# Refill and gating schedule around the second FFN product in an eight-core hybrid layer

### What does this kernel compute?

```python
xn = layernorm(x)
# branch 1: Mamba-2
proj = rmsnorm(xn) @ in_proj_w.T                 # 2048 -> 10304: X, dt, B, C, gate
X, B, C = silu(rmsnorm(conv4(proj[X, B, C])))    # 4096 + 1024 + 1024 channels
Y = ssd_chunk_scan(X, A(dt), B, C)               # 2048 x 4096
Y = rmsnorm(Y) * silu(gate)
attn = xn + Y @ out_proj_w.T                     # 4096 -> 2048
# branch 2: FFN
a = gelu(0.1 * clip(round((xn @ W1.T) / 0.1)))   # 2048 -> 8192
ffn = a @ W2.T                                   # 8192 -> 2048
out = x + attn + ffn
```

### What was edited?

Four of the tiles move to SBUF that the scan's output staging used, so that they are free before FFN1 ends, and the buffers of FFN2 shift by up to 8 KB. Group 4 is loaded in part with groups 0 to 3 and group 5 whole before FFN1 ends; group 7 goes out right behind the store of the last activation row instead of behind the residual loads. The second W2 slab waits for group 6, and the first Y and gate loads wait for group 7. The gating items are dealt out 4 a row in rows 1 to 12 and 18 to 21, instead of 3 a row from row 0. Rows 14 and 15, and rows 30 and 31, are interleaved at a distance of one group instead of four; rows 16 and 17 stay at four. The last row of out_proj finishes its four token blocks one after the other, and VectorE waits for each block by itself.

```diff
@@ -160,10 +160,10 @@
     ystage = [V(179264 + i * 2048, 1024, BF16) for i in range(4)]
 
 
-    slots = ([*range(16, 47), 0, 1, 2, 3, *range(6, 16), *range(47, 64), 4, 5])
+    slots = [*range(16, 47), 60, 61, 62, 63, *range(0, 4), *range(6, 16), *range(47, 60), 4, 5]
 
     def place(s):
-        return 2048 * s if s < 47 else 113728 + 2048 * (s - 47)
+        return 2048 * s if s < 47 else 113728 + 2048 * (s - 47) if s < 60 else 56384 + 2048 * s
 
     tile64 = [V(place(s), 1024, BF16) for s in slots]
 
@@ -181,37 +181,42 @@
         o = place(slots[k])
         return arena[:, o:o + 2048 * n].bitcast(BF16).rearrange("p (k t) -> p k t", t=1024)
 
-    w2slab = [V(97344, 64 * 128, BF16), V(148544, 64 * 128, BF16)]
-    r2 = [V(164928 + i * 4096, 1024, F32) for i in range(3)]
-    s1h, msh = V(177216, 1024, F32), V(181312, 1024, F32)
-    yacc = V(185408, L, F32)
-    ych = [V(193600 + i * 2048, 1024, BF16) for i in range(3)]
-    gch = [V(199744, 1024, BF16), V(201792, 1024, BF16), norm_slab[:, 0:1024]]
+    w2slab = [V(97344, 64 * 128, BF16), V(140352, 64 * 128, BF16)]
+    r2 = [V(156736 + i * 4096, 1024, F32) for i in range(3)]
+    s1h, msh = V(169024, 1024, F32), V(173120, 1024, F32)
+    yacc = V(187456, L, F32)
+    ych = [V(195648 + i * 2048, 1024, BF16) for i in range(3)]
+    gch = [V(201792, 1024, BF16), V(177216, 1024, BF16), norm_slab[:, 0:1024]]
     ysq = norm_slab[:, 1024:2048]
-    woslab = [V(o, 32 * 128, BF16) for o in (193600, 97344, 105536, 148544)]
-    rch = [V(o, 2048, F32) for o in (164928, 173120, 156736)]
-    otmp = [V(181312, 512, F32), V(183360, 512, F32)]
+    woslab = [V(o, 32 * 128, BF16) for o in (195648, 97344, 105536, 140352)]
+    rch = [V(o, 2048, F32) for o in (156736, 164928, 148544)]
+    otmp = [V(173120, 512, F32), V(175168, 512, F32)]
 
 
 
     def row2(u):
         return u if u < NK else u - 2 if u < NK + 2 else u - NK - 2
 
-    def pair(r):
+    def pair(r, lag):
         order = []
-        for t in range(12):
+        for t in range(8 + lag):
             if t < 8:
                 order.append((r, t))
-            if t >= 4:
-                order.append((r + 1, t - 4))
+            if t >= lag:
+                order.append((r + 1, t - lag))
         return order
 
     def alone(r):
         return [(r, j) for j in range(8)]
 
-    order2 = ([x for u in range(14) for x in alone(u)] + pair(14) + pair(16)
-              + [x for u in range(18, 30) for x in alone(u)] + pair(30))
-    order3 = pair(0) + [x for m in range(2, NK) for x in alone(m)]
+    order2 = ([x for u in range(14) for x in alone(u)] + pair(14, 1) + pair(16, 4)
+              + [x for u in range(18, 30) for x in alone(u)] + pair(30, 1))
+    def gate_items(u):
+
+        n = 4 * (u - 1) if u < 14 else 4 * (u - 6)
+        return range(n, n + 4) if 1 <= u < 13 or 18 <= u < 22 else range(0)
+
+    order3 = pair(0, 4) + [x for m in range(2, NK - 1) for x in alone(m)]
 
     ps01 = nc.alloc_psum_tensor("ps01", [128, 1024], F32)
     pb = [ps01[:, 0:512], ps01[:, 512:1024]]
@@ -424,12 +429,13 @@
                     e.wait_ge(S[f"y_st{i}"], 16 * 16)
                 for j in range(4):
                     a_load(j, 0)
+                a_load(4, 0, runs[4][:2])
             if (m, tb) == (142, 0):
                 e.wait_ge(S["mmp"], U0 + d)
-                a_load(4, 0)
+                a_load(4, 0, runs[4][2:])
             if (m, tb) == (144, 0):
                 e.wait_ge(S["mmp"], U0 + d)
-                a_load(5, 0, runs[5][:1])
+                a_load(5, 0)
             for i in at(d, 4):
                 g, c = step(i)
                 if c % 2 == 1:
@@ -442,10 +448,10 @@
 
 
         e.wait_ge(S["mmp"], 4 * NT)
-        a_load(5, 0, runs[5][1:])
         a_load(6, 0)
         e.wait_ge(S["act"], 4 * 96)
         e.dma_start(out=a_s[63], in_=arow[1][:, :]).then_inc(S["row_st1"], 16)
+        a_load(7, 0)
 
         def x_rows(u):
             g, kk = row2(u) // 4, row2(u) % 4
@@ -477,7 +483,6 @@
         ln_rows(0)
         for u in range(3):
             x_rows(u)
-        a_load(7, 0)
         for u in range(2 * NK):
             half = u // NK
             if u in (NK - 2, 2 * NK - 2):
@@ -590,7 +595,7 @@
         ssd_done(e, S)
         for u in (*range(NK), *range(NK + 2, 2 * NK)):
             if u == 1:
-                e.wait_ge(S["mmp"], 4 * NT)
+                e.wait_ge(S["t_ld6"], 16 * len(runs[6]))
             if u >= 2:
                 e.wait_ge(S["mm2"], u - 1)
             e.dma_start(out=w2slab[u % 2][:, :], in_=w2t[row2(u)]
@@ -804,6 +809,15 @@
             if j == 7:
                 mm.then_inc(S["mm3"], 1)
 
+        m = NK - 1
+        e.wait_ge(S[f"wo_ld{m % 4}"], 16 * (m // 4 + 1))
+        e.wait_ge(S["oadd"], 4 * (m - 1))
+        for tb in range(4):
+            for k in range(32):
+                mm = e.matmul(pb[4 * ((m + 1) % 2) + tb], woslab[m % 4][:, k * 128:(k + 1) * 128],
+                              q4(tile64[2 * k + tb // 2], tb % 2), start=(k == 0), stop=(k == 31))
+            mm.then_inc(S["mm3"], 1)
+
 
     def scalar_program(e, S):
         e.dma_start(out=cpk[:, :], in_=cpack).then_inc(S["const_ld"], 16)
@@ -1008,6 +1022,7 @@
                         in_=y_s[n // 2][:, (n % 2) * 1024:(n % 2) * 1024 + 1024]
                         ).then_inc(S[f"y_ld{n % 3}"], 16)
 
+        e.wait_ge(S["t_ld7"], 16 * len(runs[7]))
         for n in range(3):
             y_load(n)
             gate_load(n)
@@ -1319,7 +1334,7 @@
             rx = r2[u % 3]
             e.tensor_tensor(rx[:, :], rx[:, :], s1h[:, :], OP.mult).then_inc(S["res"], 1)
 
-            for n in range(3 * u, min(3 * u + 3, 64)):
+            for n in gate_items(u):
                 acc = yacc[:, (n % 2) * 1024:(n % 2) * 1024 + 1024]
                 e.wait_ge(S["ysq"], n + 1)
                 if n >= 2:
@@ -1341,10 +1356,10 @@
         e.wait_ge(S["yrms"], 2)
         for m in range(NK):
             rc = rch[m % 3]
-            e.wait_ge(S["mm3"], m + 1)
             e.wait_ge(S[f"o1_ld{m % 3}"], 32 * (m // 3 + 1))
             for tb in range(4):
                 n = 4 * m + tb
+                e.wait_ge(S["mm3"], m + 1 + (tb if m == NK - 1 else 0))
                 if n >= 2:
                     e.wait_ge(S["oadd"], n - 1)
                 e.tensor_tensor(otmp[n % 2][:, :], pb[4 * ((m + 1) % 2) + tb], q4(yacc, tb),
```

### What does the profiler show before the change?

One profiled execution on the slowest core, in us unless ns is written; L12 is line 12 of the kernel. 1 busy time (PEld: TensorE's weight loads), 2 busy tenths in 40 slices (PEclk: granted clock), 3 DMA queues, 4 the chain that ended last, 5 costly groups with the idle time before them and its releaser, 6 DMA issues.

```text
span 3891.0 us, 53003 instructions; the slowest of 8 cores (3855.3 to 3891.0 us)
## 1 busy us (share of the span) xinstructions
PE 3678.6 (95%) x18888; PEld 1686.6 (43%) x18888; DVE 1867.6 (48%) x2427; ACT 1418.5 (36%) x1584; POOL 120.0 (3%) x238
## 2 busy tenths in 40 slices
PE   5799999998799999999999999799997999989999
PEld 2244444443444444444444444344443444434444
DVE  5577777773222566666666665343332331111212
ACT  3344334345455776766767765110010000000000
POOL 0000000000200000000000000000000000000000
PEclk7899999999999999999999999899998999999999
DMA  5143333234888555555555557788889885784441
GB/s 153 60 87 76 69 73 76 66 73 119 228 241 238 136 141 126 135 132 133 139 136 130 133 133 176 216 187 184 179 199 277 188 162 120 138 245 125 104 124 65
DMA packets 275522, 556.83 MB, mean 143 GB/s; under 512 B 66361, under 2 KB 132025, under 8 KB 267329
## 3 DMA queue, kind: packets, MB, share of 16 engines
q1 hardware_dynamic: 219730, 347.44, 29.1%
q0 software_dynamic: 27504, 155.46, 25.1%
q10 hardware_dynamic: 28032, 50.53, 4.2%
HBM read 535.50 MB, written 173.31 MB: 182 GB/s over the span
## 4 chain that ended last, share of the span: by engine, by line
PE 71%; DMA 16%; DVE 4%; SPq 4%; issue 2%; ACT 2%; ACTq 0%; DVEq 0%
PE pb L651 45%; PE pb L800 8%; DMA yg_s<-arena 7%; PE pb L768 5%; DMA yg_s<-norm_slab 4%; PE ps L768 3%; PE ps L800 3%; DMA xt_s<-arena 3%; SPq L363 2%; PE ps L705 1%; PE pb L718 1%; PE pb L737 1%; DVE arena L1088 1%; PE pb L729 1%; DMA arena<-a_s 1%
## 5 line engine op out<-in xcount | busy, mean ns | idle before, releaser
L651 PE MATMUL pb<-arena 128*128 128x512 bf16 (+1 forms) x9280 | 2069.5, 382 | 57.4 <-DVE arena L1092 36.0
L651 PEld LDWEIGHTS pb<-arena 128*128 128x128 bf16 (+1 forms) x9280 | 908.4, 98 | 1140.0 <-issue 92.0
L768 PE MATMUL pb<-arena 128*128 128x512 bf16 x2688 | 589.1, 381 | 24.7 <-DMA arena<-a_s 23.9
L768 PEld LDWEIGHTS pb<-arena 128*128 128x128 bf16 x2688 | 263.9, 98 | 347.8 <-issue 35.7
L800 PE MATMUL pb<-arena 128*128 128x512 bf16 x1536 | 379.6, 384 | 11.0 <-DMA arena<-yg_s 11.0
L768 PE MATMUL ps<-arena 128*128 128x512 bf16 x1408 | 311.7, 383 | 30.0 <-DMA arena<-a_s 26.2
L1135 DVE TENSOR_SCALAR arena<-pb 128x512 f32<-128x512 f32 x256 | 176.2, 688 | 297.6 <-PE pb L651 295.3
L1018 ACT ACTIVATE norm_slab<-arena 128x1024 bf16<-128x1024 bf16 x64 | 67.6, 1057 | 628.1 <-DMA yg_s<-arena 365.0
L1327 DVE TENSOR_TENSOR arena<-arena,norm_slab 128x1024 f32<-128x1024 f32 x64 | 78.3, 1223 | 377.2 <-ACT norm_slab L1018 376.7
L1131 DVE TENSOR_TENSOR arena<-pb,arena 128x512 f32<-128x512 f32 x128 | 87.8, 690 | 333.4 <-PE pb L651 318.9
L867 ACT ACTIVATE arena<-arena 128x2048 bf16<-128x2048 bf16 x48 | 91.7, 1910 | 407.5 <-DVE arena L1155 407.5
(11 more groups left out here) (137 smaller groups left out, 2749.5 us busy)
## 6 DMA issues: line engine op xcount, KB each, us to landing
arena<-w2t POOLq DMA_DIRECT2D x30, 2048.0 KB, 17.9
arena<-w_in POOLq DMA_DIRECT2D x80, 512.0 KB, 5.5
arena<-w1t POOLq DMA_DIRECT2D x64, 512.0 KB, 6.1
a_s<-arena SPq DMA_DIRECT2D x64, 512.0 KB, 4.6
arena<-es_s SPq DMA_DIRECT2D x120, 256.0 KB, 4.0
arena<-xt_s SPq DMA_DIRECT2D x128, 224.0 KB, 4.6
craw_s<-arena SPq DMA_DIRECT2D x48, 512.0 KB, 3.0
xt_s<-arena SPq DMA_DIRECT2D x128, 160.0 KB, 5.5
```

The costliest lines, as they stand in the source:

```text
L651: mm = e.matmul(bank[0:w, :], wsl[m % NW][:, k * w:(k + 1) * w], q4(xn[k], tb), start=(k == 0), stop=(k == NK - 1))
L768: mm = e.matmul(pb[2 * (u % 3) + tb], w2slab[u % 2][:, k * 128:(k + 1) * 128], q4(tile64[k], tb), start=(k == 0), stop=(k == 63))
```

### How long did it take before?

| what | value |
|---|---|
| median of three runs (lowest to highest) | 4015.47 us (3894.88 to 4481.1) |
| the profiled execution: its time; span of its slowest core | 3892.57 us; 3891.0 us |
| spans of the eight cores | 3855.3 to 3891.0 us |
| TensorE busy over the span (granted clock 0.973) | 3678.6 us, 95% |
| VectorE; ScalarE busy | 48%; 36% |
| 2400 to 2500 us: TensorE busy, granted clock, DMA share | 94.76 of 100, 0.97, 0.82 |
| 2500 to 2600 us | 77.42, 0.88, 0.83 |
| 2600 to 2700 us | 100.00, 1.00, 0.88 |
| 2900 to 3000 us | 76.07, 0.88, 0.93 |
| 3400 to 3450 us | 39.72 of 50, 0.90, 1.00 |
| 3600 to 3700 us | 100.00, 1.00, 0.45 |
| matmuls behind a gap: 16 from 2495.27 us; from 2951.01 us | 6.37 us; 5.30 us |
| the same 16 at full clock (3402.08 us on, by the chain) | 3.45 us |

### Did it help?

Change in run time: +0.31%.

The change made the kernel a little slower. Set against the kernel before on the same chip, executions in which some cores were granted a lower clock left out, the ratio is 1.0031 (95% interval 1.0019 to 1.0043), some 12 us. The lowest times are 3903.39 us after and 3894.33 us before. The profiled execution took 3904.67 us; its slowest core has a span of 3903.1 us, against 3891.0 before. In the new file the FFN2 matmul is L773, VectorE's evacuation of an FFN2 row L1352, the out_proj matmul L805.

A forecast was written before the change was run, and what follows sets the result against it. TensorE was taken as the bound, at 216 ns a matmul. About 60 us back at the seams, less most likely 45 for denser gating, gave 3880 us against 3893; 3835 to 3920 in 8 of 10 cases.

The forecast's parts named there:

- Start of FFN2, 20 us back: At FFN2's start, of 33 us lost, 20 come back; the later second W2 slab loses 5 to 15 us anew.
- Half change, all 30 us back: At FFN2's half change, with gating paused, VectorE is no longer late, loads go out in time and all 30 us return.
- Dense gating, 30 to 60 us, most likely 45: Four items take 34 us in a 27.6 us row; rows 8 to 15 wait for evacuations, 30 to 60 us, likeliest 45.
- its slower case: No slack and a granted clock falling at each gating stall: gating costs 100 us, the kernel ends near 3930 us.
- Two rows of slack in PSUM: In FFN2, PSUM banks give TensorE two rows of slack, used up after six or seven rows of four gating items.
- Seam at out_proj, 17 us down to 10: At rows 30 and 31, distance one needs the second row's slab early; about 10 of the 17 us stay lost.
- Tail, 4 us: At the kernel's end, the last row's four blocks of evacuation mostly overlap with matmuls, which gives 4 us.

### Why was the prediction wrong?

The forecast was 3880 us against 3893 for the kernel before, a slight gain: about 60 us back at the seams, 45 lost to the denser gating. The kernel became 0.31% slower (interval 0.19 to 0.43%), near 3905. The time lies inside the range given, and the direction was wrong. Two terms of the sum failed, by 30 us together. The gating cost 61 us instead of 45, and the seam at out_proj, where 7 us were to come back, lost 7 more. The other three terms (start 20, half change 30, tail 4) were right within 1.5 us. The mechanism of the gating was the one forecast; its price left out that the shorter distance spends the same slack in PSUM, and that matmuls behind these stalls run slowly.

**The main cause.** The change deals four gating items to each of rows 1 to 12 instead of three to every row. An item is paced by its store and loads, not by arithmetic: in the kernel before, ScalarE waited 317 of the 390 us from 2530 to 2920 us for stores of gated Y to land. Before the change items came every 9.8 us (42 items, first to last start 2513.6 to 2917.2), and with four a row every 8.5, so a row of 27.6 us has room for about three and not for four. With four a row VectorE falls behind, its evacuations come late, and TensorE, which may run ahead only until its PSUM banks have been used up, waits: 51 us on the slowest core and 38 to 51 on all eight, against under 1 us before. That is shown from both sides. The new dealing alone, in the kernel before, brought evacuation waits of 20 to 36 us on six cores and of 39 and 48 on the other two, and a lowest time 18 us above that of the kernel before. Three items a row with the pause in rows 13 to 17 kept, in the changed kernel, removed these waits before the half change (1.5 and 1.6 us were left, on two cores); its span was 3867.3 us instead of 3903.1, and its time 1.1% below the kernel before (interval 0.65 to 1.63%).

Why the items are slow is read from the queues of the kernel before (start us, us, instruction; the GpSimd line issues a slab of W2, the first ScalarE line a store of gated Y, and the second is the load that waits until that store has landed):

```profile
2640.83 0.53 POOL L596 DMA_DIRECT2D arena<-w2t  x1 [27.10 <-PE pb L768]
...
2641.30 0.33 ACTq L1021 DMA_DIRECT2D yg_s<-norm_slab  x1
...
2658.73 0.33 ACTq L1002 DMA_DIRECT2D norm_slab<-gate_s  x1
...
2659.28 0.33 ACTq L1021 DMA_DIRECT2D yg_s<-arena  x1
...
2665.75 0.33 ACTq L1002 DMA_DIRECT2D arena<-gate_s  x1
```

The store issued behind the slab holds ScalarE for 17 us, the next for 6. The chain of the kernel before shows the same from 2617 to 2907 us in each row of 27.6 us: one store of 14.9 to 21.5 us, the others 3.1 to 6.6. The Trainium skill, DMA: Bandwidth & Descriptors, section "Issuing engines are not separate DMA queues", says that transfers started by different engines run on the same 16 DMA engines and interleave; the trace agrees, since a store of ScalarE lands late beside a slab of GpSimd. Whether bandwidth or turn-taking makes it late was not tried.

Point by point:

- *Start of FFN2, 20 us back:* right in size. Row 0 took 37.4 us instead of 58.8, 21.4 less. The reason for what stayed was not the one forecast, so the size was partly luck: the second W2 slab, which was to cost 5 to 15 us, did not keep TensorE waiting; the last tile group still came 7.3 us late.
- *Half change, all 30 us back:* right in what was measured. From row 15's first group to row 18, 32.0 us were lost before and 2.4 after, with no wait for tiles. That is the pause's doing: with three a row from row 0 and no pause, in the changed kernel, 18.2 us of tile waits were back. But there was luck in it: the distance of one costs a wait for row 15's slab too, which the forecast counted at rows 30 and 31 alone. The stall for VectorE hid it; with three a row and the pause kept it came out, 11.8 us.
- *Dense gating, 30 to 60 us, most likely 45:* right in kind, and too small; this is the larger of the two steps that failed. The pace was met: four items a row were estimated at 34 us, and 48 items took from 2529.1 to 2930.7, 33.5 us for each of 12 rows. But the rows from 1 to the first group of row 15 lost 61.4 us: 51.0 of idle time and 10.4 in matmuls that run slowly behind the stalls. The granted clock was 0.90 and 0.69 in the stretches from 2850 to 2900 and from 2900 to 2950 us, in which three of the stalls lie, and 1.00 in the same stretches before. The forecast kept the clock for its slower case and left it out of the likeliest one.
- *Two rows of slack in PSUM:* part of the same step. The forecast let TensorE run two rows ahead of VectorE's evacuations and counted the distance of one group only at the slabs and the refills. With a distance of one group instead of four, row 15 begins 10.4 us sooner after row 14 and asks for its banks that much sooner. With rows 14 and 15 back at four the longest wait fell from 21.6 to 11.9 us, and the evacuation waits together from 44 to 38 us on average over the eight cores.
- *Seam at out_proj, 17 us down to 10:* wrong by 14 us, the other step that failed. It lost 25.2 us (11.8 before out_proj, 13.4 in it) where 18.3 were lost before. The new slab wait of 9.1 us at row 31 was forecast, but the wait for gated tiles was taken to disappear and stayed at 11.3 us. In the sync program the second half of the refill stands behind the store of row 30, and that row now ends three groups later: the first half had gone out by 3419.75 us, the store went out at 3437.45, when VectorE had evacuated row 30, and the first load of the second half at 3437.87. No run moved that store, so this cause is read and not tested. With rows 30 and 31 back at four the slab wait was gone and the tile wait still 11.3 us.
- *Tail, 4 us:* right. From VectorE's first evacuation behind the last matmul to the end it was 4.6 us instead of 8.8.
- *The late start of gating* behind the tile loads is not the cause. With three a row and the pause kept gating starts as late, and the evacuation waits were gone. Without the wait for the last tile group, in the changed kernel, gating began 6.5 us sooner, the evacuation waits were still 45.9 us, and the tile wait at the start grew from 7.3 to 13.8.

### What carries over to other kernels?

Before work is packed more densely into rows, read the pace of one item from the chain of waits and set it against the row: an engine that is idle half the time can still be at its limit if each item waits for a store to land. Slack that no wait shows (here two rows of PSUM banks) is spent silently, and a change that starts a row sooner spends it as well; count both against the same slack. To clear a seam by pausing side work, move that work to where there is room (here behind the seam) rather than in front of it.

### What was not expected?

Two things. The second W2 slab, now asked for only when tile group 6 has landed, did not hold TensorE up at row 1: the group landed 8 us after FFN2's first matmul (the slab was issued at 2477.9 us, the matmul began at 2469.80), not 15, and the slab had 29 us until row 1 at 2507.18. And the delay seems to limit itself: with four items a row an item took 8.5 us (48 items, 2529.1 to 2930.7), with three a row and no stalls 9.7 (36 items, 2537.0 to 2877.7). A held-up TensorE asks for fewer W2 slabs in the same time, from 2560 to 2860 us 20.97 MB against 23.07 before, and the stores between the slabs come back in about 5 us. That this makes the difference fits the trace and was not tested.
